# Three graph hops by Strassen's identity, with sums of adjacency quadrants made ahead of them and in hop one

## Chip, cores and metric

One core of one Trainium2 chip runs the whole kernel. The metric is the device time of one execution in microseconds (us), the median of several runs. Engines are named as in the profile: PE is TensorE (PEld its weight loads), DVE VectorE, ACT ScalarE, POOL GpSimd, SP the SyncE queue that issues most DMAs.

## What is computed

`x` is 4096 x 256, `adj` is a symmetric 4096 x 4096 matrix of zeros and ones. A graph attention layer comes first (twice the attention matrix is applied, with small layers and norms between), then a layernorm, and then the part that the change rewrites:

```python
out = x @ weight[0]
p = x
for idx in range(1, 4):
    p = adj @ p
    out = out + p @ weight[idx]
x = layernorm(x + out, axis=-1)
```

The kernel uses Horner's form: with W0 to W3 the weights (W0 with the identity added), z = x W3, then three times z = adj z + x Wk for k = 2, 1, 0, and a layernorm of the rows at the end. One `adj z` is a **hop**: 4096 x 4096 times 4096 x 256.

## The kernel before, in words

**Stages in time.** First application of the attention (0 to about 980 us): four blocks b (two halves of 2048 target nodes by two pairs of heads), each of 8 iterations j of four steps t, one step for 128 source nodes. Per step ACT makes a tanh and an exp of 128 x 4096 scores (`scores`, `exps`), DVE multiplies them by the mask in two halves (`mask_scores`, L1003), PE contracts them (`step`). Blocks 0 and 2 read the f32 adjacency, cast it to bytes on DVE (L1118) and store it (`read_adjacency`); blocks 1 and 3 read the bytes (`read_masks`, L303). SP spills the scores of every second step, 2 MB each (`spill`), and ACT waits for that spill before it uses the ring's slot again, four steps later. An encoder stage, the second application (to about 1520 us) and a decoder stage follow; none of them is touched. 

**The stage ahead of the hops** (about 1570 to 1692 us): for each of 8 chunks of 512 rows ACT applies a batch norm, DVE adds x (`add_x`) and takes row statistics (`row_variance`), PE turns the chunk (`turn`, 8 transposes) and multiplies it with the four weights (`row_products`, 16 matmuls of 512 columns for two row tiles), ACT keeps three products (L900) and the fourth, z, rounded to fp32r (L901), and DVE makes what the rounding left (`split`, L1305). POOL stores the products (L1442). PE waits for `split` of two tiles earlier before it reuses a bank.

**The hops** (1690 to 2387 us). z is held as two fp32r numbers, high part and rest (`q0`, `q1`: 128 x 32 tiles x 2 x 256), so that the adjacency, exact in fp32r, times both gives nearly f32 accuracy. In `hop_block` a block of 512 target rows is summed: `contract` takes the adjacency tile (128 x 128) as stationary operand and the 512 numbers of z (2 x 256) as moving one, over 32 source tiles and 4 row tiles, 128 matmuls per block, 8 blocks per hop. SP loads 256 KB of adjacency bytes into `adj8` (L436), ACT casts them to fp32r into `adjr` (L907, two buffers of 16 matmuls each). DVE's `hop_sums` adds high part, rest and `xw` (L1333, L1335) and makes the next hop's pair (L1339, L1341) or, in hop three, the layernorm; `ending` does the last block's in two halves (L1355 to L1377), while `contract_by_pairs` (L696) finishes the second half of the block. Every engine works its program in order, waits on semaphores are written by hand, and the hop loops are `Fori` loops.

## Time and profile before

| | |
|---|---|
| median of 3 runs | 2398.08 us (2394.34 to 2399.37) |
| the profiled execution's own time | 2397.01 us |
| its span (first to last instruction) | 2395.4 us |
| TensorE busy | 2125.2 us, 89% of the span |
| ScalarE busy | 1896.2 us, 79% |
| VectorE busy | 1311.7 us, 55% |
| DMA | 500.50 MB, mean 209 GB/s |

The profiled execution is one run of its own; its span leaves out 1.6 us around the first and last instruction. Busy shares are means over stages with different limits, so they are read by stage: the 40 slices of the page first, then windows of one stage, then single instructions in order of time.

### The profile page before, as it was taken

The page shows a single profiled execution, that of the slowest core. Times are in us where ns is not written, and L with a number is a line of the kernel's source. Part 1 is how long each engine was busy: PE and PEld are TensorE (multiplying, and loading weights), DVE is VectorE, ACT ScalarE, POOL GpSimd, SP SyncE. Part 2 cuts the span into 40 slices and gives each one's busy share as a digit, 9 for nine tenths or more (in the row PEclk, how much of TensorE's full clock was granted, in tenths as well). Part 3 has the DMA queues.
Part 4 walks back from the last instruction along what each step waited for, and adds up shares of the span by engine and source line. Part 5 has one row for each costly group of instructions (what it writes and reads, how often), then busy time and mean ns, then how long its engine had stood idle before and what let it go on. Part 6 is the DMA issues. An engine that isn't in the chain of part 4 may idle for free.

```text
span 2395.4 us, 27962 instructions
## 1 busy us (share of the span) xinstructions
PE 2125.2 (89%) x10020; PEld 1079.1 (45%) x10020; DVE 1311.7 (55%) x1263; ACT 1896.2 (79%) x1010; POOL 80.4 (3%) x105
## 2 busy tenths in 40 slices
PE   6998777777778777789999999979999999999998
PEld 2333222222222222343333333334788888888887
DVE  6887876688788766776767676643111111112222
ACT  7999999999999999869999999634555555555554
POOL 0000000000000000001010101011000000000000
PEclk8999999999999999999999999989999999999999
DMA  7999644489985445268998989323333323333333
GB/s 268 356 342 341 262 175 175 193 292 334 326 327 211 176 183 204 100 232 333 348 335 347 337 307 337 132 88 132 119 92 94 94 88 92 88 92 97 109 105 97
DMA packets 155334, 500.50 MB, mean 209 GB/s; under 512 B 11120, under 2 KB 89840, under 8 KB 128272
## 3 DMA queue, kind: packets, MB, share of 16 engines
q1 hardware_dynamic: 144960, 452.05, 52.5%
q0 software_dynamic: 8304, 33.04, 3.9%
q10 hardware_dynamic: 2016, 14.68, 1.7%
q8 instruction: 36, 0.59, 0.1%
q14 instruction: 18, 0.15, 0.0%
HBM read 327.69 MB, written 172.03 MB: 209 GB/s over the span
## 4 chain that ended last, share of the span: by engine, by line
PE 44%; ACT 27%; issue 15%; DVE 9%; DMA 3%; ACTq 0%; DVEq 0%; SPq 0%; POOL 0%; POOLq 0%
PE psA L683 15%; PE psB L683 14%; ACT ring L777 12%; ACT ring L754 9%; DVE ring L1003 6%; PE psA L539 6%; ACT ring L786 5%; PE psB L659 5%; PE psB L545 3%; DMA adj_scratch<-mask 1%; DMA scores_scratch<-ring 1%; PE psB L539 1%; PE psA L464 1%; DMA mask<-adj_scratch 0%; DVE hT L1047 0%
## 5 line engine op out<-in xcount | busy, mean ns | idle before, releaser
L1003 DVE TENSOR_TENSOR ring<-ring,mask 128x2048 f32<-128x2048 f32 x384 | 862.6, 2288 | 348.4 <-ACT ring L754 193.7
L539 PE MATMUL psA<-ring,lhs 128*64 128x512 f32 x3072 | 707.6, 606 | 209.0 <-DVE ring L1003 190.4
L777 ACT ACTIVATE ring<-f_rows,f_half 128x2048 f32<-128x2048 f32 x382 | 742.2, 1988 | 18.9 <-issue 6.2
L907 ACT ACTIVATE adjr<-adj 128x2048 fp32r<-128x2048 uint8 x192 | 368.1, 1918 | 325.4 <-PE psA L683 164.8
L539 PEld LDWEIGHTS psA<-ring,lhs 128*64 128x64 f32 x3072 | 235.9, 139 | 661.4 <-issue 587.4
L754 ACT ACTIVATE ring<-ring 128x4096 f32<-128x4096 f32 x128 | 461.0, 3601 | 0.0
L683 PE MATMUL psA<-q,adjr 128*128 128x512 f32 (+1 forms) x1536 | 350.5, 389 | 0.0
L683 PE MATMUL psB<-q,adjr 128*128 128x512 f32 (+1 forms) x1520 | 346.5, 389 | 0.0
L683 PEld LDWEIGHTS psA<-q,adjr 128*128 128x128 f32 x1536 | 288.3, 188 | 60.3 <-issue 0.5
L683 PEld LDWEIGHTS psB<-q,adjr 128*128 128x128 f32 x1520 | 285.3, 188 | 59.2
L545 PE MATMUL psB<-ring,ones 128*32 128x512 f32 x2048 | 246.2, 598 | 0.0
L539 PE MATMUL psB<-ring,lhs 128*64 128x512 f32 x1024 | 228.3, 598 | 12.8 <-DVE ring L1003 11.4
L786 ACT ACTIVATE ring<-ring 128x2048 f32<-128x2048 f32 x128 | 236.5, 1894 | 0.0
L1333 DVE TENSOR_TENSOR xw<-psA,xw 128x1024 f32<-128x1024 f32 x12 | 14.7, 1225 | 286.9 <-PE psA L683 286.9
L1333 DVE TENSOR_TENSOR xw<-psB,xw 128x1024 f32<-128x1024 f32 x11 | 13.5, 1225 | 259.5 <-PE psB L683 259.5
L539 PEld LDWEIGHTS psB<-ring,lhs 128*64 128x64 f32 x1024 | 79.0, 137 | 162.1 <-issue 144.0
L545 PEld LDWEIGHTS psB<-ring,ones 128*32 128x32 f32 x2048 | 53.4, 109 | 180.6 <-issue 180.6
L659 PE MATMUL psB<-hopw,yT 128*128 128x512 f32 x256 | 113.2, 601 | 0.0
L1415 POOL DMA_DIRECT2D mask<-adj_scratch x64 | 48.9, 764 | 1393.8 <-DVE ring L1003 1371.9
L900 ACT ACTIVATE products<-psB,row_rstd 128x768 f32<-128x768 f32 x32 | 28.8, 901 | 68.8 <-PE psB L659 68.8
L1118 DVE CAST mask<-mask 128x2048 uint8<-128x2048 f32 x64 | 78.1, 1221 | 7.5 <-DMA adj_scratch<-mask 6.6
L659 PEld LDWEIGHTS psB<-hopw,yT 128*128 128x128 f32 x256 | 48.8, 193 | 58.7 <-issue 58.1
(117 smaller groups left out, 756.4 us busy)
## 6 DMA issues: line engine op xcount, KB each, us to landing
scores_scratch<-ring SPq DMA_DIRECT2D x64, 2048.0 KB, 7.5
ring<-scores_scratch SPq DMA_DIRECT2D x64, 2048.0 KB, 9.1
mask<-in_adjT SPq DMA_DIRECT2D x64, 1024.0 KB, 8.5
adj<-adj_scratch SPq DMA_DIRECT2D x192, 256.0 KB, 2.6
adj_scratch<-mask SPq DMA_DIRECT2D x64, 256.0 KB, 8.7
mask<-adj_scratch SPq DMA_DIRECT2D x64, 256.0 KB, 3.1
mask<-adj_scratch POOLq DMA_DIRECT2D x64, 256.0 KB, 8.5
f_rows<-f_scratch ACTq DMA_DIRECT2D x14, 1024.0 KB, 8.5
```

Source lines behind the costliest of these rows:

```text
L539: mm = pe.matmul(acc[D * hh:D * hh + D, at], lhs[:, t, hh * D:(hh + 1) * D], ring[:, t, hh, at], start=first, stop=last, tile_position=(0, ...
L545: mm = pe.matmul(den[g:g + 32, k // 2 * BANK:(k // 2 + 1) * BANK], ones[:, 0:32], ring[:, t, hh, k * BANK:(k + 1) * BANK], start=first, st ...
L659: mm = pe.matmul(psB[:, at:at + BANK], yT[:, c, q, t * P:(t + 1) * P], hopw[:, q, half * BANK:(half + 1) * BANK], start=q == 0, stop=q == ...
L683: mm = pe.matmul(acc[:, m * BANK:(m + 1) * BANK], adjr[:, s, t, m * P:(m + 1) * P], src[:, ds(j, 1)].rearrange("p a k f -> p (a k f)"), st ...
L754: act.activation(both, both, ACT.Exp, scale=0.5).then_inc(exp_done[t], 1)
L777: act.activation(ring[:, t, hh], f1, ACT.Tanh, bias=f2_half[:, ds(j * STEPS + t, 1), 2 * q + hh], scale=0.5).then_inc(tanh_done[t], 1)
L786: act.activation(ring[:, t, hh], ring[:, t, hh], ACT.Exp, scale=0.5).then_inc(exp_done[t], 1)
L900: act.activation(products[c][:, t], src[:, 0:HOPS * F], ACT.Copy, scale=row_rstd[:, c, t:t + 1])
L907: act.activation(adjr[:, s].rearrange("p t x -> p (t x)"), adj8[:, s], ACT.Copy).then_inc(cast_done[s], 1)
L1003: dve.tensor_tensor(ring[:, t, hh], ring[:, t, hh], m, ALU.mult).then_inc(masked[t], 1)
L1118: dve.tensor_copy(mask8[:, t % 2], mask[:, t % 2]).then_inc(adj8_ready[t], 1)
L1415: pool.dma_start(mask8[:, t // 2].rearrange("p (h x) -> p h x", h=QUARTERS), at).then_inc(mask2_in[t // 2], 16)
```

## The change

**Seven products in place of eight.** adj is cut into quadrants of 2048 x 2048, z into quadrants of 2048 rows x 128 columns. A hop is seven products of a left operand (`LEFT`: a sum of adjacency quadrants, or one quadrant) and a right one (`RIGHT`: a quadrant of z, or a sum or difference of two). Each product is worked in four units (`QUARTERS`, 512 target nodes each): `multiply` issues 4 groups g x 4 tiles t x 2 (high part, rest) = 32 matmuls, in which z is now the stationary operand (128 x 128) and 512 columns of the adjacency are the moving one; both parts of z add up in one PSUM bank. The result is transposed (features x nodes). DVE's `add_unit` adds each unit to the quadrants of the result (`quads`), PE turns finished 128 x 512 pieces back (`turn_quads`, 4 transposes each, 16 pieces per hop, where `TURNS` says), and DVE's `write_row_tiles` adds `xw` and writes z.

**Casts.** `adjr` has four buffers, each of 8 matmuls; ACT casts groups 0 to 2 of a unit, DVE group 3. Where a sum of bytes has 1 added (`SHIFTED`), the cast takes it off.

**Sums of quadrants.** They are made as packed bytes, four per int32 word, and stored in DRAM. Three of the five (`sum_early`) are made by DVE in block 3 of the first application, one set of 128 x 2048 bytes in every second step, with four loads and three stores of 256 KB on SP's queue. The other two (`sum_quarters`, two xors and two adds per set) are made in the stage ahead of the hops (8 sets) and in hop one (8 sets, in units 1, 3, ... 15). DVE's `split` goes away; `mix_right`, `round_right` and `rest_right` make a right operand from z for each product.

**Order.** The loops of block 3 on SP and DVE, and all loops of the hops, are written out. The last rows' layernorm is done on ACT (`norm_rows`) for all but two tiles.

```diff
+LEFT = [0, (1, 1), 1, (0, 0), 2, 3, 4]
+RIGHT = [((0, 0),), ((1, 0), "subtract", (0, 0)), ((1, 1),), ((0, 1), "subtract", (1, 1)),
+         ((0, 0), "add", (1, 1)), ((1, 0), "add", (1, 1)), ((0, 0), "add", (0, 1))]
+SHIFTED = (5, 6)
+LAST_ADDED = ((5, 3), (1, 6))
+TURNS = [((5, 1, 3), (0, 0, 0)), ((5, 1, 3), (0, 1, 0)), ((5, 2, 3), (0, 0, 1)), ((5, 2, 3), (0, 1, 1)),
+         ((5, 3, 3), (0, 0, 2)), ((5, 3, 3), (0, 1, 2)), ((6, 0, 3), (0, 0, 3)), ((6, 0, 3), (0, 1, 3)),
+         ((6, 1, 3), (1, 0, 0)), ((6, 1, 3), (1, 1, 0)), ((6, 2, 3), (1, 0, 1)), ((6, 2, 3), (1, 1, 1)),
+         ((6, 3, 2), (1, 0, 2)), ((6, 3, 2), (1, 1, 2)), ((6, 3, 2), (1, 0, 3)), ((7, 0, 2), (1, 1, 3))]
...
+            def read_last_masks(b, j):
+                it = b * ITERS + j
+                for t in range(STEPS):
+                    ahead = t + 2 - STEPS * (t >= 2)
+                    sp.wait_ge(masked[t], 2 * it + 2)
+                    if t < 2 or j < ITERS - 1:
+                        load_mask(adj8_step(b // PAIRS, j + (t >= 2), ahead), ahead, t % 2)
+                    if t % 2:
+                        spill(it, t)
+                    else:
+                        q = 2 * j + t // 2
+                        if q:
+                            store_early(q - 1)
+                        for k in range(4):
+                            sp.dma_start(early_in[:, k], bytes_of(k // 2, k % 2, q // GROUPS, q % GROUPS)
+                                         ).then_inc(early_read, 16)
...
+            def load_quarters(q):
+                if q >= 2:
+                    sp.wait_ge(quarters_summed, halves_cast + 2 * (q - 1))
+                for k in range(4):
+                    sp.dma_start(quarter_in[:, q % 2, k], bytes_of(k // 2, k % 2, q // GROUPS, q % GROUPS)
+                                 ).then_inc(quarter_read[q % 2], 16)
+            def store_sums(q):
+                for k in range(2):
+                    sp.wait_ge(quarters_summed, halves_cast + 2 * q + k + 1)
+                    sp.dma_start(sums_dram[EARLY + k, q], sums8[k][:]).then_inc(sums_stored[EARLY + k], 16)
+            def load_left(n, p, c):
+                u = unit(n, p, c)
+                for g in range(GROUPS):
+                    if u:
+                        sp.wait_ge(cast_done[g], u + START)
+                    if isinstance(LEFT[p], int):
+                        if n == 0:
+                            sp.wait_ge(sums_stored[LEFT[p]], sums_before(LEFT[p]) + 16 * SUM_UNITS)
+                        at = sums_dram[LEFT[p], c * GROUPS + g]
+                    else:
+                        at = bytes_of(*LEFT[p], c, g)
+                    sp.dma_start(adj8[g][:], at).then_inc(mask_in[g], 16)
...
+            load_quarters(0)
+            load_quarters(1)
+            load_xT(2)
+            load_xT(3)
+            for q in range(CHUNKS):
+                store_sums(q)
+                load_quarters(q + 2)
+                if q + 4 < CHUNKS:
+                    load_xT(q + 4)
+                if q == CHUNKS - 3:
+                    load_left(0, 0, 0)
+            for k in range(2):
+                sp.wait_ge(prod_stored[k], 16 * CHUNKS // 2)
             for n in range(HOPS):
-                with sp.Fori(0, BLOCKS) as ib:
-                    for c in range(2):
-                        with sp.Fori(0, ITERS // 2) as jp:
-                            for s in range(2):
-                                sp.wait_ge(cast_done[s], n * APP + ib * ITERS + c * (ITERS // 2) + jp + START)
...
+                for p in range(PRODUCTS):
+                    for c in range(QUARTERS):
+                        if n or p or c:
+                            load_left(n, p, c)
+                        for q in range(CHUNKS, SUM_UNITS):
+                            if unit(n, p, c) == summed_at(q) + 3:
+                                store_sums(q)
+                                if q + 2 < SUM_UNITS:
+                                    load_quarters(q + 2)
+                        if p >= PRODUCTS - 2:
+                            load_xw(n, (p - PRODUCTS + 2) * QUARTERS + c)
...
+                    pe.wait_ge(prod_hi, tile - 1)
...
+            def turn_quads(n, after):
+                for i, (place, (rows, half, c)) in enumerate(TURNS):
+                    if place != after:
+                        continue
+                    r = n * len(TURNS) + i
+                    pe.wait_ge(unit_added, unit(n, LAST_ADDED[rows][half], c) + 1)
+                    if r >= 4:
+                        pe.wait_ge(z_written, r - 3)
+                    for t in range(CT):
+                        here = slice(c * BANK + t * P, c * BANK + (t + 1) * P)
+                        mm = pe.transpose(psB[:, (r % 4) * BANK + t * P:(r % 4) * BANK + (t + 1) * P],
+                                          quads[:, rows, half, here], ident[:])
+                    mm.then_inc(quads_turned, 1)
+            def multiply(n, p, c):
+                u = unit(n, p, c)
+                acc = psA[:, (u % 4) * BANK:(u % 4 + 1) * BANK]
+                if c == 0:
+                    pe.wait_ge(right_ready, n * PRODUCTS + p + 1)
+                if u >= 4:
+                    pe.wait_ge(unit_added, u - 3)
+                w = right[(n * PRODUCTS + p) % 2]
+                for g in range(GROUPS):
+                    pe.wait_ge(cast_done[g], u + 1 + START)
+                    for t in range(STEPS):
+                        for k in range(2):
+                            mm = pe.matmul(acc, w[:, g * STEPS + t, k], adjr[:, g, t], start=g + t + k == 0,
+                                           stop=g == GROUPS - 1 and t == STEPS - 1 and k == 1)
+                    mm.then_inc(hop_contracted[g], 1)
+                    if n and p == 0:
+                        turn_quads(n - 1, (PRODUCTS, c, g))
+                    turn_quads(n, (p, c, g))
+            for c in range(2):
+                pe.wait_ge(row_stats[c], CHUNKS // 2)
+            pe.wait_ge(prod_hi, NT)
             for n in range(HOPS):
-                if n:
-                    pe.wait_ge(hop_q, 2 * BLOCKS * n - 1)
-                final = n == HOPS - 1
...
+            def cast(n, p, c, g):
+                u = unit(n, p, c)
+                act.wait_ge(mask_in[g], masks_read + 16 * (u + 1))
+                act.wait_ge(hop_contracted[g], u + START)
+                act.activation(adjr[:, g].rearrange("p t x -> p (t x)"), adj8[g][:], ACT.Copy,
+                               bias=-1.0 if p in SHIFTED else 0.0).then_inc(cast_done[g], 1)
...
+            cast(0, 0, 0, 1)
+            cast(0, 0, 0, 2)
...
+            def sum_early(q):
+                a11, a12, a21, a22 = [early_in[:, k].bitcast(I32) for k in range(4)]
+                to = [tile[:].bitcast(I32) for tile in early8]
+                dve.wait_ge(early_read, halves_read + 16 * 4 * (q + 1))
+                for o in range(EARLY):
+                    dve.wait_ge(sums_stored[o], sums_before(o) + 16 * q)
+                dve.tensor_tensor(to[0], a21, a22, ALU.add).then_inc(early_summed, 1)
+                dve.tensor_tensor(to[2], a11, a22, ALU.add).then_inc(early_summed, 1)
+                dve.tensor_tensor(to[1], a11, a12, ALU.add).then_inc(early_summed, 1)
...
+            def sum_quarters(q):
+                a11, a12, a21, a22 = [quarter_in[:, q % 2, k].bitcast(I32) for k in range(4)]
+                to = [tile[:].bitcast(I32) for tile in sums8]
+                dve.wait_ge(quarter_read[q % 2], halves_read + 16 * 4 * (q // 2 + 1))
+                if q:
+                    for o in (3, 4):
+                        dve.wait_ge(sums_stored[o], 16 * q)
+                dve.tensor_scalar(to[0], a22, ONE_OF_EACH, None, ALU.bitwise_xor)
+                dve.tensor_scalar(to[1], a11, ONE_OF_EACH, None, ALU.bitwise_xor).then_inc(flipped, 1)
+                dve.wait_ge(flipped, halves_cast + q + 1)
+                dve.tensor_tensor(to[0], to[0], a12, ALU.add).then_inc(quarters_summed, 1)
+                dve.tensor_tensor(to[1], to[1], a21, ALU.add).then_inc(quarters_summed, 1)
...
+            def round_right(gp):
+                if gp >= 2:
+                    dve.wait_ge(hop_contracted[GROUPS - 1], QUARTERS * (gp - 1) + START)
+                src = right_source(gp)
+                dve.tensor_copy(right[gp % 2][:, :, 0], src).then_inc(right_hi, 1)
+            def rest_right(gp):
+                src = right_source(gp)
+                dve.wait_ge(right_hi, gp + 1)
+                dve.tensor_tensor(right[gp % 2][:, :, 1], src, right[gp % 2][:, :, 0].bitcast(F32), ALU.subtract
+                                  ).then_inc(right_ready, 1)
...
+                if ch == CHUNKS // 2 + 1:
+                    dve.wait_ge(prod_hi, HALF_T)
+                    round_right(0)
+                    rest_right(0)
...
+            def cast(u, p):
+                g = GROUPS - 1
+                dve.wait_ge(mask_in[g], masks_read + 16 * (u + 1))
+                dve.wait_ge(hop_contracted[g], u + START)
+                to = adjr[:, g].rearrange("p t x -> p (t x)")
+                if p in SHIFTED:
+                    dve.tensor_scalar(to, adj8[g][:], -1.0, None, ALU.add).then_inc(cast_done[g], 1)
                 else:
-                    layernorm(2 * ib + c, total, total, out_ready)
-            def ending():
...
+            def add_unit(u, part=slice(0, BANK), done=0):
+                p, c = u // QUARTERS % PRODUCTS, u % QUARTERS
+                new = psA[:, (u % 4) * BANK + part.start:(u % 4) * BANK + part.stop]
+                c11, c12, c21, c22 = [quads[:, k // 2, k % 2, c * BANK + part.start:c * BANK + part.stop] for k in range(4)]
+                dve.wait_ge(hop_contracted[GROUPS - 1], u + 1 + START)
+                dve.wait_ge(unit_added, u + done)
+                if p == 0:
+                    dve.tensor_copy(c21, new)
+                    ins = dve.tensor_copy(c22, new)
+                elif p == 1:
+                    dve.tensor_tensor(c21, c21, new, ALU.add)
+                    ins = dve.tensor_copy(c11, new)
...
-                if last:
-                    hop_sums(n, BLOCKS - 1, 0)
-                    ending()
+                for p in range(PRODUCTS):
+                    for c in range(QUARTERS):
+                        u, gp = unit(n, p, c), n * PRODUCTS + p
+                        cast(u, p)
+                        if u:
+                            add_unit(u - 1)
+                        if n == final:
+                            finish_rows()
+                        before = (p, c - 1, GROUPS - 1) if c else (p - 1, QUARTERS - 1, GROUPS - 1)
+                        write_rows(n, before)
+                        if n == final:
+                            rows_normal(before)
+                        if n and p == 0 and c == 1:
+                            write_rows(n - 1, (PRODUCTS, 0, GROUPS - 2))
+                        for q in range(CHUNKS, SUM_UNITS):
+                            if u == summed_at(q):
+                                sum_quarters(q)
+                        if gp + 1 < HOPS * PRODUCTS:
+                            at = c if gp else c - 1
+                            if at == 0:
+                                if gp == 0:
+                                    dve.wait_ge(prod_hi, NT)
+                                    for k in range(2):
+                                        dve.wait_ge(prod_stored[k], 16 * CHUNKS // 2)
+                                mix_right(gp + 1)
+                            elif at == 1:
+                                round_right(gp + 1)
+                            elif at == 2:
+                                rest_right(gp + 1)
...
+            u, end = HOPS * UNITS - 1, CHUNKS - 1
+            base = CHUNKS + 3 * end
+            turned_before = HOPS * len(TURNS) - 1
+            for k in range(2):
+                add_unit(u, slice(k * BANK // 2, (k + 1) * BANK // 2), k)
+            row_moments(end - 1)
+            dve.wait_ge(out_ready, end - 1)
+            for k in range(2):
+                pair = slice(2 * k, 2 * k + 2)
+                write_row_tiles(turned_before, (2 * k, 2 * k + 2), turned_before + k + 1, 3 * k)
+                if k == 0:
+                    row_shift(end - 1)
+                dve.wait_ge(z_written, turned_before + k + 1)
+                for t in (2 * k, 2 * k + 1):
+                    ins = dve.bn_stats(ln_stats[:, 1, t], rows_of[end][:, t])
+                ins.then_inc(ln_small_done, 1)
...
+            for k in range(2):
...
+            dve.wait_ge(ln_small_done, base + 6)
+            for t in (2, 3):
+                ins = dve.tensor_scalar(rows_of[end][:, t], rows_of[end][:, t], ln_small[:, 1, 1, t:t + 1],
+                                        ln_small[:, 1, 2, t:t + 1], ALU.mult, ALU.add)
+            ins.then_inc(ending_ready, 1)
```

## Rows read from the trace of the kernel before

**Rows 1.** The page: 40 slices of the span, in tenths
```profile
PE   6998777777778777789999999979999999999998
ACT  7999999999999999869999999634555555555554
```

**Rows 2.** Windows: busy us (instructions) of PE, PEld, DVE, ACT, POOL; clock, DMA share, GB/s
```profile
490.00:740.00 250.00, 190.41 (x1072) 56.45 (x1064) 206.87 (x144) 242.23 (x100) 0.00 (x0) 0.98 0.89 317
740.00:980.00 240.00, 186.94 (x1044) 57.03 (x1044) 168.77 (x110) 237.12 (x101) 1.68 (x2) 0.98 0.50 192
1575.00:1690.00 115.00, 115.00 (x309) 53.88 (x308) 35.52 (x100) 51.14 (x76) 13.62 (x15) 0.99 0.35 125
2000.00:2100.00 100.00, 100.00 (x443) 82.81 (x442) 15.96 (x15) 52.80 (x28) 0.00 (x0) 1.00 0.30 91
```

**Rows 3.** Timeline: the hops' first matmul, the last 16, and the last operation
```profile
1690.12 29.61 PE L683 MATMUL psA<-q,adjr 128*128 128x512 f32 x128
2383.24 3.79 PE L696 MATMUL psB<-q,adjr 128*128 128x512 f32 x16
2392.12 0.73 DVE L1377 TENSOR_SCALAR total<-total,ln_small 128x256 f32<-128x256 f32 x2
```

**Rows 4.** Timeline of PE: eight transposes and what follows them
```profile
1581.36 1.04 PE L649 MATMUL psA<-ident,yT 128*128 128x128 f32 x8
1582.23 13.90 PE L659 MATMUL psB<-hopw,yT 128*128 128x512 f32 x32
```

**Rows 5.** Groups by line: busy us, mean ns of one | idle before
```profile
L683 PE MATMUL psA<-q,adjr 128*128 x768 | 176.0, 389 | 0.0
L907 ACT ACTIVATE adjr<-adj 128x2048 fp32r<-128x2048 uint8 x190 | 364.4, 1918 | 325.4 <-PE psA L683 164.8 <-PE psB L683 160.6
L1118 DVE CAST mask<-mask 128x2048 uint8<-128x2048 f32 x64 | 78.1, 1221 | 7.5 <-DMA adj_scratch<-mask 6.6
L1339 DVE CAST q<-total 128x1024 f32 x16 | 11.1, 694 | 2.6 <-DVE total L1335 2.6
L1357 DVE TENSOR_TENSOR total<-psB,xw 128x512 f32<-128x512 f32 x2 | 1.4, 692 | 0.1
```

**Rows 6.** Timeline: the end of the stage ahead of the hops
```profile
1683.55 0.30 PEld L659 LDWEIGHTS psB<-hopw,yT 128*128 128x128 f32 x2 [0.59 <-DVE q L1305]
1691.52 0.47 ACT L901 ACTIVATE q<-psB,row_rstd 128x256 fp32r<-128x256 f32 x1
1692.28 0.75 POOL L1442 DMA_DIRECT2D xw_scratch<-products  x1 [12.98 <-ACT q L901]
```

**Rows 7.** DMA issues of the whole span: KB each, median us to landing
```profile
scores_scratch<-ring SPq DMA_DIRECT2D x64, 2048.0 KB, 7.5
...
adj<-adj_scratch SPq DMA_DIRECT2D x192, 256.0 KB, 2.6
adj_scratch<-mask SPq DMA_DIRECT2D x64, 256.0 KB, 8.7
xw_scratch<-products POOLq DMA_DIRECT2D x8, 1536.0 KB, 6.7
```

**Rows 8.** Timeline of PE: the same 16 matmuls before and after a pause
```profile
492.47 3.65 PE L539 MATMUL psA<-ring,lhs 128*64 128x512 f32 x16 [1.78 <-DVE ring L1003]
503.01 6.16 PE L539 MATMUL psA<-ring,lhs 128*64 128x512 f32 x16 [5.03 <-DVE inv_den L1065]
```

**Rows 9.** DVE's masks of a step, block 3; an ACT wait (total, times, longest), block 2
```profile
854.76 4.49 DVE L1003 TENSOR_TENSOR ring<-ring,mask 128x2048 f32<-128x2048 f32 x2 [2.66 <-ACT ring L754]
...
ACT ring L777 <- DMA scores_scratch<-ring: 5.2, 2, 4.7
```

**Rows 10.** Timeline: pieces of the last block's layernorm
```profile
2387.19 0.75 DVE L1360 BATCH_NORM_STATS2 ln_stats<-total 128x6 f32<-128x256 f32 x2
2387.98 0.25 DVE L1364 BATCH_NORM_AGGREGATE ln_mom<-ln_stats 128x2 f32<-128x6 f32 x2
...
2391.10 0.79 POOL L1461 TENSOR_TENSOR ln_small<-ln_small,minus_half 128x2 f32<-128x2 f32 x1 [1.87 <-DVE ln_small L1367]
```

More of the change, by code:

```diff
@@ L374, in _ @@
                         load_adj(half + 1, 0, t, t)
+                if b == BLOCKS - 1:
+                    for j in range(ITERS - 1):
+                        read_last_masks(b, j)
+                    store_inv(b - 1)
+                    read_last_masks(b, ITERS - 1)
+                    continue
                 body(b, 0, False)
@@ L420, in _, with load_xT @@
                 second(b, ITERS - 1)
-            sp.wait_ge(contracted[STEPS - 1], 2 * APP + START)
-            for ch in range(CHUNKS):
+            def load_xT(ch):
                 c = ch % 2
@@ L913, in _ @@
                 if ch == CHUNKS - 1:
-                    for s in range(2):
-                        cast(0, s)
+                    cast(0, 0, 0, 0)
                 keep_products(ch)
@@ L918, in _ @@
                     bn_apply(ch + 2)
+            cast(0, 0, 0, 1)
+            cast(0, 0, 0, 2)
             for n in range(HOPS):
-                with act.Fori(0 if n else 1, APP) as u:
-                    for s in range(2):
-                        cast(n * APP + u, s)
+                for p in range(PRODUCTS):
+                    for c in range(QUARTERS):
+                        for g in range(GROUPS - 1):
+                            if n or p or c:
+                                cast(n, p, c, g)
+                        if n == HOPS - 1 and unit(0, p, c) >= UNITS - 4:
+                            norm_rows(unit(0, p, c) - UNITS + 4)
+            for b in range(4, CHUNKS - 1):
+                norm_rows(b)
+            norm_rows(CHUNKS - 1, 0, 2)
         @block.vector
@@ L1150, in _ @@
                         part(b - 1)
+                    if b == BLOCKS - 1 and u % 2:
+                        sum_early(u // 2)
+                if b == BLOCKS - 1:
+                    for u in range(len(end_parts), NT):
+                        first(b, u // STEPS, u % STEPS)
+                        if u % 2:
+                            sum_early(u // 2)
+                    continue
                 with dve.Fori(len(end_parts) // STEPS, ITERS - 1) as j:
@@ new lines, in quadrant, with mix_right, right_source @@
+            def quadrant(rows, half):
+                return z[:, rows * HALF_T:(rows + 1) * HALF_T, half * P:(half + 1) * P]
+            def mix_right(gp):
+                spec = RIGHT[gp % PRODUCTS]
+                if len(spec) == 3:
+                    a, op, b = spec
+                    dve.tensor_tensor(mixed[:], quadrant(*a), quadrant(*b), ALU.add if op == "add" else ALU.subtract
+                                      ).then_inc(right_mixed, 1)
+            def right_source(gp):
+                spec = RIGHT[gp % PRODUCTS]
+                if len(spec) == 1:
+                    return quadrant(*spec[0])
+                dve.wait_ge(right_mixed, gp // PRODUCTS * 5 + sum(len(r) == 3 for r in RIGHT[:gp % PRODUCTS + 1]))
+                return mixed[:]
@@ new lines, in write_row_tiles @@
+            def write_row_tiles(r, tiles=(0, CT), count=None, bank=None):
+                n, i = r // len(TURNS), r % len(TURNS)
+                rows, half, c = TURNS[i][1]
+                pair = n * CHUNKS + rows * QUARTERS + c
+                a, b = tiles
+                bank = r % 4 if bank is None else bank
+                first, f = rows * HALF_T + c * CT, slice(half * P, (half + 1) * P)
+                dve.wait_ge(xw_in[pair % XW], 16 * (pair // XW + 1))
+                dve.wait_ge(quads_turned, count or r + 1)
+                dve.tensor_tensor(z[:, first + a:first + b, f],
+                                  psB[:, bank * BANK + a * P:bank * BANK + b * P].rearrange("p (t x) -> p t x", t=b - a),
+                                  xw[:, pair % XW, a:b, f], ALU.add).then_inc(z_written, 1)
@@ new lines, in _, with write_rows, rows_normal @@
+            final = HOPS - 1
+            gate = [0]
+            def write_rows(n, after):
+                done = False
+                for i, (place, (rows, half, c)) in enumerate(TURNS):
+                    if place == after:
+                        write_row_tiles(n * len(TURNS) + i)
+                        done = True
+                if done:
+                    dve.wait_ge(z_written, n * len(TURNS) + sum(place <= after for place, _ in TURNS))
+            def rows_normal(place):
+                for b in range(CHUNKS - 1):
+                    rows, c = b // QUARTERS, b % QUARTERS
+                    whole = max(at for at, (r, _, k) in TURNS if (r, k) == (rows, c))
+                    if whole == place:
+                        row_moments(b)
+                        gate[0] = b + 1
```

350 lines of the change are left out of this document (165 added, 185 removed).

## The prediction

> **What bounds the kernel now.** I read the 40 slices first, then windows of one stage, then single instructions. The slices [rows 1] show a first part (slices 0 to 15) in which ScalarE is at 9 tenths and TensorE at 7 to 8, and a last part, from slice 28 on, in which TensorE is at 9 in each slice while ScalarE is at 5. The windows say the same in us: in 100 us of a hop TensorE is busy for 100, ScalarE for 52.8 and VectorE for 16 [rows 2], and the stage ahead of the hops is all TensorE too (115.00 of 115). So in the last 700 us of the span only what TensorE does counts; in block 3 of the first application only ScalarE does (237 of 240 us), and VectorE has 71 us free there.
>
> The pace of TensorE in the hops comes from the starts of the first of 3072 matmuls, 1690.12, and of the 3057th, 2383.24 [rows 3]: 693.12 / 3056 = 0.2268 us each. The last 16 take 3.79 us; less one full length of 0.39 [rows 5] that is 3.40 for 15, 0.227 again. These are written out, not in a loop, and add four times in a row into one bank, so neither the unrolled form nor the longer sums in a bank should alter the pace. The last ends at 2387.03, and what follows it takes 2395.4 - 2387.03 = 8.4 us.
>
> **The change part by part**, against the profiled execution's 2397.0 us (1.1 below the median; 1.6 of it outside the span).
>
> *Matmuls.* A hop is now 7 products x 4 units x 32 = 896 matmuls of the same form (128x128 fp32r stationary, 512 columns moving) in place of 1024: 384 fewer in three hops, x 0.2268 = **-87.1 us**.
>
> *Transposes.* 47 pieces x 4 = 188 lie between the matmuls (the last four are in the ending). Eight transposes of the same form, between matmuls, start at 1581.36 and the next matmul starts at 1582.23 [rows 4]: 0.109 each, 188 x 0.109 = **+20.5**. Lower bound 128 columns at the hops' pace per column, 0.057 each, 10.7; upper bound a transpose's own length, 1.04 - 7 x 0.109 = 0.28, with nothing overlapped, 52. I take the row, since pieces come in pairs, eight transposes as there. The Trainium skill's page "TensorE: Matmul & The Clock Gate" (Part 4: PE-mode transpose) gives about 275 ns for a 128x128 transpose within a kernel; by that figure the term would be an estimated 51.7 and the sum 31 us higher. The trace has that as the length of one, but not as the spacing.
>
> *Start of the hops.* TensorE no longer waits for VectorE's `split` in the last chunk, where it lost 0.59 [rows 6]; nor does ScalarE do two casts ahead of the last chunk, only one. But TensorE now waits for the last product tile's evacuation, which ended at 1691.99 and will at 1691.4: first matmul at about 1691.5 against 1690.12, **+1.4** (0.5 to 2.5). ScalarE's casts of groups 1 and 2 start only then, 1.92 each [rows 5] against 1.81 of matmuls per group: **+0.2**.
>
> *Unit 1 waits for a store.* SP is moved behind `prod_stored` before it issues any adjacency load of unit 1. The last store of products is issued at 1692.28 [rows 6], about 1691.7 now, and lands 6.7 later [rows 7], at 1698.4. Then group 0 is loaded (2.6 to land) and cast (1.92): ready at 1702.9, while unit 0 ends at 1691.5 + 0.2 + 7.26 = 1699.0. TensorE stands for **+4.0** (2 to 7; no row has a lone store with loads around). After a pause of 5.03 the same 16 matmuls took 6.16 instead of 3.65 [rows 8], so the clock has to come back: **+2.5** (0 to 3).
>
> *VectorE in the hops.* Per unit (7.26 us of TensorE): the cast of group 3, nearest row the cast of 2048 elements the other way, 1.22 [rows 5], upper bound the two-input speed of the masks, 2.25 [rows 9]; one or two operations of 512 from PSUM, 0.69 each; in three of four units a step of the right operand, 2.25, 1.3 or 2.25. Per product that is 4.9 + 5.5 + 5.8 = 16.2 us, with the slow cast 20.4, of 29.0. This lies beside TensorE's work. ScalarE has 3 x 1.92 = 5.8 of 7.26 per unit, also beside it. The operands of the next hop are in time, since rows of z are written in units 5 and 6 in the order in which products 0 and 1 want them; by the same durations VectorE has added each unit before TensorE turns it.
>
> *Sums in hop one.* In odd units VectorE also waits until the former sums are stored, an issue that SP makes only after VectorE's cast of the same unit: 1.2, some 0.4 for the issue, 2.6 to land [rows 7]: 4.2 us into the unit, then two xors and two adds of 512 words, 2.0 to 2.8 (nearest row the 0.69 of 512 elements). In unit 3 the rest of the next right operand (2.25) comes behind that: done at about 9.3, **+2** on unit 4 (0 to 5), since it is needed at 7.26. In later odd units only the rounding (1.3) follows, and the rest has a unit of its own. SP's left loads of those units queue behind 1.5 MB of others: **+2** for the seven (0 to 8). What hides the rest is that group 3 is wanted only 5.4 us into a unit; were that cover gone, each odd unit would cost some 2 us more.
>
> *The stage ahead.* A chunk (32 matmuls, 8 transposes) takes TensorE about 14.6 us [rows 4]; VectorE is busy for 35.52 of 115, 4.5 per chunk [rows 2], sheds `split`, and gets 2 to 2.8, once 3.6 more for the first right operand. SP's added issues there are six of 256 KB per chunk, read or stored one chunk ahead. Hidden by TensorE's own work: **0**; without that cover, 0.5 to 1 per chunk.
>
> *Block 3.* VectorE is idle for 2.66 beside 4.49 of masks in each step of 7.3 us [rows 9] and gets three adds, 3 x 0.69 = 2.1, every second step: hidden. SP gets seven more issues per two steps, and the traffic rises from 192 GB/s by 29.4 MB in 240 us to about 315, what block 2 has [rows 2]. In block 2 ScalarE waited 5.2 us for spills [rows 9]. At the start of block 3 VectorE also ends block 2 (reciprocals) and will be up to 5 us late, and the spill of a slot with it. ScalarE comes back to a slot after four steps, 29.2 us; its own work on it takes one and a half (10.9), the masks 4.5, issue and landing of the spill 7.9 [rows 7]: about 5.9 us of slack, an estimate. **+3** (0 to 12).
>
> *The ending.* From the last matmul's end: VectorE finishes the turned rows (0.4), adds two halves (0.8), takes the moments of block 6 (twice 0.75 + 0.25, and 0.2), writes two tiles (0.4), waits for POOL's power on block 6 (to 4.6), then statistics 0.75, aggregate 0.25 and so on, again for the second pair, POOL's 0.79 [rows 10], the scaling 0.73 and the store, 2.55 from the last scaling's end to the span's [rows 3]: 12.0 in place of 8.4, **+3.6** (2 to 7). Before, a good half of the sums ran beside the last matmuls.
>
> Sum: -87.1 + 20.5 + 1.4 + 0.2 + 4.0 + 2.5 + 2 + 2 + 0 + 3 + 3.6 = **-47.9**: 2349.1 for an execution like the profiled one, and with 1.1 for the median **2350 us**, 2.0% faster. A measurement of this kernel can tell about 0.2% (5 us) from no change.
>
> **The rivals.** (1) *Dearer transposes*: if each is spaced by its own length, 0.28 in place of 0.109, 188 x 0.17 = +32, 2382. Against it stands the pace of [rows 4]; for it, that transposes between fp32r matmuls, each with a new weight load around it, are shown nowhere. (The page named above would have it so.) (2) *VectorE sets the pace in part of the hops*: with the slow cast, word operations at 1.4 each and stores that land late, odd units of hop one cost 2 us each and heavy units of products 5 and 6 about 0.3: +20, 2370. (3) *No stalls*: the store lands early, unit 4 and block 3 cost nothing: 2350 - 13 = 2337. (4) *Slower*: the loads close a loop. Each group has one byte buffer, so a cast frees it, SP loads it, and the next cast waits: 1.92 + landing per unit. Below a landing of 7.26 - 1.92 = 5.3 us TensorE does not notice; above it each of 84 units pays the difference, and at 5.3 + (47.9 + 4.8) / 84 = 5.9 us the kernel is slower by over 0.2%. Loads of 256 KB took 2.6 in the hops, but a store of that size 8.7 in a stretch above 300 GB/s [rows 7, 2]; at 8.7 the time would be 2350 + 84 x 3.4 = 2636. The hops' traffic will be about 150 GB/s (250 in hop one's odd units) against 91 now, far nearer the first row. (5) *Another pace of the matmuls*, as the operands' roles are swapped and 32 in a row add into one bank: 0.010 us more or less is 27 us, 2377 or 2323; only four in a row are shown.
>
> **How the numbers follow.** Forecast 0.66; dearer transposes 0.08; VectorE in part 0.10; no stalls 0.07; the load loop 0.04; another pace 0.05. The forecast's own bounds are 2350 - 12 and + 20, since the terms do not fail together. To hold 8 in 10 the range takes in the third case and most of the second: 2335 to 2373. Slower comes from the load loop and a remnant of the others, 0.05; within 0.2% 0.01; faster 0.94.
>
> **What would show it.** In the profile after: 2688 matmuls 0.227 apart; groups of eight transposes of 0.9 us; a pause of about 4 us at the start of unit 1 behind a cast, with a clock of 0.5 behind it; about 2 us at unit 4 behind the rest of the right operand; a first application that ends within 5 us of before; about 12 us behind the last matmul. The prediction is wrong if the pace differs, if TensorE waits for casts in most units, or if ScalarE waits in block 3 for more than 12 us.

## The result, and the profile after

The changed kernel took 2369.24 us (2365.11 to 2371.52), the kernel before 2398.72 in the same series: ratio 0.988, interval 0.986 to 0.990. That is 29 us less; the forecast was 48 less (2350, range 2335 to 2373). The profiled execution took 2370.22 with a span of 2368.5. I take it apart against the 2395.4 of before by where each stage begins and ends.

The page after, same slices as [rows 1], with DMA:

```profile
PE   6988887778777777689999999979989999999998
ACT  7999999999999999769999999944467767767777
GB/s 249 355 343 332 268 196 183 183 262 341 327 336 271 288 289 292 293 76 323 328 351 331 353 327 312 320 71 231 248 185 242 204 165 146 143 200 144 146 173 191
```

In tenths the shape is the same: ScalarE leads in the first part (block 3 apart, see below), TensorE in the last, with ScalarE now at 7 tenths there. Windows of the changed kernel, columns as in [rows 2]:

```profile
740.00:980.00 240.00, 185.24 (x990) 52.23 (x988) 185.94 (x150) 231.58 (x96) 0.00 (x0) 0.93 0.79 292
1720.00:1730.00 10.00, 6.85 (x18) 5.45 (x19) 5.79 (x8) 7.61 (x5) 0.00 (x0) 0.66 0.69 202
2000.00:2100.00 100.00, 100.00 (x447) 82.93 (x446) 52.03 (x53) 75.17 (x42) 0.00 (x0) 1.00 0.57 162
```

In a stretch of hop two TensorE is busy for 100 of 100 us at full clock, with VectorE at 52 and ScalarE at 75 beside it: there the change does what it should. In 240 us of block 3 ScalarE is busy for 231.58 where it had 237.12, and at the beginning of the hops TensorE stands still and runs at a lower clock.

The start of the hops in the timeline of TensorE, with what ended each pause:

```profile
1688.30 1.04 PE L794 MATMUL psA<-ident,yT 128*128 128x128 f32 x8
1689.18 20.77 PE L804 MATMUL psB<-hopw,yT 128*128 128x512 f32 x48
1711.46 7.54 PE L848 MATMUL psA<-adjr,right 128*128 128x512 f32 x32 [1.51 <-issue]
1723.15 24.71 PE L848 MATMUL psA<-adjr,right 128*128 128x512 f32 x96 [4.16 <-ACT adjr L1062]
1751.24 8.96 PE L848 MATMUL psA<-adjr,right 128*128 128x512 f32 x31 [3.38 <-DVE right L1530]
```

Unit 1's cast waits for its load, and SP issues that load only when the last store of products, issued by POOL, has landed 7.0 us later:

```profile
1711.54 0.75 POOL L1750 DMA_DIRECT2D xw_scratch<-products  x1 [12.29 <-ACT z L1042]
1718.53 10.76 SPq L547 DMA_DIRECT2D adj<-sums_scratch  x9
```

Unit 0 is done in 7.54, unit 1 waits 4.16 for that cast, units 1 to 3 take 24.71 where 95 x 0.2268 + 0.39 = 21.9 would do, unit 4 waits 3.38 for the right operand, and 31 matmuls then take 8.96 instead of 7.2.

But the first matmul comes at 1711.46, 21.3 us later than at 1690.12 before [rows 3]; only 2.0 of that arise behind the last `turn` (1711.46 - 1688.30 = 23.16, before 21.11). The rest is older. Block 3 shows in ScalarE's timeline. Before: the load of f1 rows that is issued in step 1 of the block, and the first copy after it:

```profile
731.38 0.82 ACTq L747 DMA_DIRECT2D f_rows<-f_scratch  x2
...
977.86 0.60 ACT L852 ACTIVATE inv_blk<-psB 128x512 f32<-128x512 f32 x1 [0.78 <-PE psB L567]
```

After:

```profile
734.31 0.81 ACTq L888 DMA_DIRECT2D f_rows<-f_scratch  x2
...
995.08 0.60 ACT L993 ACTIVATE inv_blk<-psB 128x512 f32<-128x512 f32 x1 [2.24 <-PE psB L712]
```

246.5 us have become 260.8: block 3 costs 14.3. ScalarE is idle for 1.9 of them before and for 14.9 after (windows of just these stretches, columns as in [rows 2]):

```profile
731.38:977.86 246.48, 191.32 (x1081) 57.27 (x1074) 172.59 (x113) 244.55 (x103) 1.68 (x2) 0.98 0.51 197
734.31:995.08 260.77, 200.99 (x1080) 57.22 (x1072) 199.28 (x160) 245.87 (x103) 1.69 (x2) 0.93 0.81 294
```

What VectorE waited for in it, from the waits (total, times, longest), and the group of the first early sum:

```profile
DVE early L1277 <- DMA early_in<-adj_scratch: 57.7, 14, 5.5
DVE ring L1167 <- ACT ring L895: 2.7, 1, 2.7
...
L1277 DVE CUSTOM_DVE_ANT_0 early<-early_in 128x1024 uint16<-128x1024 uint16 x16 | 11.0, 688 | 57.7 <-DMA early_in<-adj_scratch 57.7
```

Before, VectorE waited for ScalarE (2.66 in a step [rows 9]); now it waits for loads, 57.7 us in all, and for ScalarE hardly ever. So the bound of block 3 has changed. VectorE's and SP's timelines of two steps:

```profile
854.27 4.48 DVE L1167 TENSOR_TENSOR ring<-ring,mask 128x2048 f32<-128x2048 f32 x2
862.80 0.69 DVE L1277 CUSTOM_DVE_ANT_0 early<-early_in 128x1024 uint16<-128x1024 uint16 x1 [4.05 <-DMA early_in<-adj_scratch]
863.40 0.69 DVE L1278 CUSTOM_DVE_ANT_0 early<-early_in 128x1024 uint16<-128x1024 uint16 x1
864.01 0.68 DVE L1279 CUSTOM_DVE_ANT_0 early<-early_in 128x1024 uint16<-128x1024 uint16 x1
864.61 0.22 DVE L1175 COPY lhs<-values 128x128 f32<-128x128 f32 x1
864.75 4.49 DVE L1167 TENSOR_TENSOR ring<-ring,mask 128x2048 f32<-128x2048 f32 x2
...
854.66 1.51 SPq L439 DMA_DIRECT2D sums_scratch<-early  x3
856.22 2.27 SPq L432 DMA_DIRECT2D early_in<-adj_scratch  x4
858.78 0.38 SPq L363 DMA_DIRECT2D mask<-adj_scratch  x1
859.20 0.51 SPq L366 DMA_DIRECT2D scores_scratch<-ring  x1
869.26 0.38 SPq L363 DMA_DIRECT2D mask<-adj_scratch  x1
```

SP issues the stores and loads when the masks of an even step are done (854.2). VectorE goes straight on to the odd step, is done at 858.7, and waits for the last load until 862.8; then it sums and masks the next even step, to 869.2, where SP issues the next ones. That is a circle of 15.0 us, the next one 16, and ScalarE's two steps need 14.6. Of the 8.6 us from 854.2 to 862.8, SP's issues take 4.2 (to 858.49) and the landing of the last load 4.3.

The ending, from the last matmuls to VectorE's last scaling:

```profile
2354.91 2.10 PE L848 MATMUL psA<-adjr,right 128*128 128x512 f32 x8
2357.04 0.95 DVE L1584 TENSOR_TENSOR quads<-quads,psA 128x256 f32<-128x256 f32 x2 [0.57 <-PE psA L848]
2364.97 0.74 DVE L1695 TENSOR_SCALAR z<-z,ln_small 128x256 f32<-128x256 f32 x2
```

The last matmul ends at 2357.01, the span 11.5 later, against 8.4 before.

### The profile page after: what moved, and what is told of

Same layout as the page of the kernel before. It is cut to its first block, busy times and chain, and to the rows that moved or that the text cites. A ratio compares the mean times of both kernels' runs of the same rounds, so it can differ in the third digit from the quotient of the medians.

```text
span 2368.5 us, 26710 instructions
## 1 busy us (share of the span) xinstructions
PE 2085.6 (88%) x9828; PEld 1032.3 (44%) x9828; DVE 1577.6 (67%) x1559; ACT 2009.8 (85%) x1100; POOL 78.1 (3%) x98
## 4 chain that ended last, share of the span: by engine, by line
PE 39%; ACT 24%; issue 14%; DVE 12%; DMA 7%; SPq 3%; ACTq 0%; DVEq 0%; POOL 0%; POOLq 0%
PE psA L848 23%; ACT ring L918 12%; DVE ring L1167 8%; ACT ring L895 6%; ACT ring L927 5%; PE psA L684 5%; PE psB L804 5%; DMA early_in<-adj_scratch 3%; PE psB L690 2%; DMA adj_scratch<-mask 2%; DMA scores_scratch<-ring 1%; SPq L432 1%; PE psB L831 1%; SPq L439 1%; ACT adjr L1062 1%
## 5 line engine op out<-in xcount | busy, mean ns | idle before, releaser
L684 PE MATMUL psA<-ring,lhs 128*64 128x512 f32 x3072 | 722.0, 616 | 209.0 <-DVE ring L1167 189.9
L848 PE MATMUL psA<-adjr,right 128*128 128x512 f32 x2688 | 622.2, 392 | 9.9 <-ACT adjr L1062 4.6
L1062 ACT ACTIVATE adjr<-adj 128x2048 fp32r<-128x2048 uint8 x252 | 465.3, 1910 | 167.3 <-PE psA L848 139.1
L848 PEld LDWEIGHTS psA<-adjr,right 128*128 128x128 f32 x2688 | 505.3, 189 | 118.0 <-ACT adjr L1062 4.6
L1557 DVE CAST adjr<-adj 128x2048 fp32r<-128x2048 uint8 x60 | 73.5, 1225 | 181.0 <-PE psA L848 155.8
L1555 DVE TENSOR_SCALAR adjr<-adj 128x2048 fp32r<-128x2048 uint8 x24 | 29.4, 1227 | 87.6 <-PE psA L848 87.6
L1175 DVE COPY lhs<-values 128x128 f32 (+1 forms) x256 | 50.8, 219 | 3.3 <-issue 2.4
L1277 DVE CUSTOM_DVE_ANT_0 early<-early_in 128x1024 uint16<-128x1024 uint16 x16 | 11.0, 688 | 57.7 <-DMA early_in<-adj_scratch 57.7
```

The lines of the kernel that those rows point to most:

```text
L684: mm = pe.matmul(acc[D * hh:D * hh + D, at], lhs[:, t, hh * D:(hh + 1) * D], ring[:, t, hh, at], start=first, stop=last, tile_position=(0, ...
L848: mm = pe.matmul(acc, w[:, g * STEPS + t, k], adjr[:, g, t], start=g + t + k == 0, stop=g == GROUPS - 1 and t == STEPS - 1 and k == 1)
L1062: act.activation(adjr[:, g].rearrange("p t x -> p (t x)"), adj8[g][:], ACT.Copy, bias=-1.0 if p in SHIFTED else 0.0).then_inc(cast_done[g], 1)
L1175: dve.tensor_copy(lhs[:, t:t + 1], values[:, ds(j * STEPS + t, 1), q * P:(q + 1) * P]).then_inc(lhs_ready[t], 1)
L1557: dve.tensor_copy(to, adj8[g][:]).then_inc(cast_done[g], 1)
```

## Experiments

Each is an edit of the changed kernel. The kernel before took 2398.48 us beside the first four experiments and 2397.05 beside the last three, so differences across the two groups carry about 1.5 us more. "Block 3" below is measured between the two ScalarE rows shown above: 246.5 before, 260.8 after.

**Early loads sooner.** SP stores a set and loads the next one right after it is summed, one masked step earlier:

```diff
                     if t % 2:
                         spill(it, t)
+                        store_early(2 * j + t // 2)
+                        load_early(2 * j + t // 2 + 1)
-                    else:
-                        q = 2 * j + t // 2
-                        if q:
-                            store_early(q - 1)
-                        for k in range(4):
...
+                    elif j == 0 and t == 0:
+                        load_early(0)
```

> The changed kernel, but in block 3 SP stores the early sums and issues the four loads for the next set right after the former set is summed (odd step), not after the next step is masked. Same loads, stores and sums. Theory (a closed loop on VectorE: masks of step 2q, issue and landing of three stores and four loads about 8.6 to 9.5 us, sums 2.0, together 15 to 16 us for two steps against ScalarE's 14.6): VectorE's 57.7 us of waiting for early_in falls under 15 us, block 3 (255.5 us from its first tanh to the first copy of inv_blk; 241.2 in the kernel before) falls to 241 to 244, total about 11 to 14 us less, near 2357. Rival, the added traffic itself (292 GB/s): block 3 stays within 3 us of 255. Rival, VectorE's added work (33 us): the same, 250 or more.

Measured: 2350.17 us (2349.1 to 2351.18), 19 less than the changed kernel. Block 3 took 246.7 (730.75 to 977.49 in its profile), its full 14 us back, and VectorE waited for ScalarE again, and for `early_in` once, for 1.6 us:

```profile
854.74 4.49 DVE L1170 TENSOR_TENSOR ring<-ring,mask 128x2048 f32<-128x2048 f32 x2 [0.86 <-ACT ring L898]
859.14 0.22 DVE L1178 COPY lhs<-values 128x128 f32<-128x128 f32 x1
862.03 4.50 DVE L1170 TENSOR_TENSOR ring<-ring,mask 128x2048 f32<-128x2048 f32 x2 [2.66 <-ACT ring L898]
866.44 0.69 DVE L1280 CUSTOM_DVE_ANT_0 early<-early_in 128x1024 uint16<-128x1024 uint16 x1
```

```profile
740.00:980.00 240.00, 187.57 (x1044) 57.20 (x1044) 196.63 (x158) 236.62 (x100) 1.69 (x2) 0.98 0.84 314
```

(The first fence is its VectorE timeline, the second its window over block 3.) It moves the same bytes in less time, 314 GB/s, and VectorE is busy for more of the window, so neither the traffic nor VectorE's added work costs anything. Both rivals fall. The gain exceeds the 14 us of block 3 by 5. Between the two profiled executions 3.6 us lie before block 3, where the kernels are the same: the row in its step 1 stands at 730.75 here, 734.31 after, 731.38 before, and between 730.9 and 733.3 in all the other variants, so that much is scatter between executions. But the medians have another reason to differ by more than 14. In the three experiments below that leave block 3 as it is in the changed kernel, it took 263.8, 265.8 and 261.8 us, so its cost is 14 to 19 us and the profiled 14.3 is the least of the four; in the three kernels with the sooner loads it took 246.4 to 246.8.

**Loads ahead of stores.** The same step, the other order of issue:

```diff
                         if q:
-                            store_early(q - 1)
+                            sp.wait_ge(early_summed, halves_cast + EARLY * q)
                         for k in range(4):
...
+                        if q:
+                            store_early(q - 1)
```

> The changed kernel, but at each even step of block 3 SP issues the four loads of early_in ahead of the three stores of the former sums. Closed loop theory: the stores' issue (1.5 us) and part of their 0.75 MB leave the loop, two steps take 13.5 to 14.6, so block 3 falls to 241 to 247, a smaller or equal gain than with sooner loads; total 8 to 13 us less. Traffic or VectorE's work as the cause: nothing changes, since bytes and operations are the same.

Measured: 2367.06 us (2365.0 to 2368.84), block 3 262.3 (731.10 to 993.45): no gain. My expectation was wrong. Its waits say why:

```profile
DVE early L1279 <- DMA sums_scratch<-early: 57.9, 14, 5.4
```

`sum_early` also waits until the former sums are stored. Put behind the loads, the stores end the wait in their place, 57.9 us for 57.7. It is the landing of all seven transfers that is in the circle, and their order does not matter.

**Wait for the stored products later.** SP waits for them ahead of the first load of `xw`, not ahead of unit 1's adjacency loads:

```diff
-            for k in range(2):
-                sp.wait_ge(prod_stored[k], 16 * CHUNKS // 2)
             for n in range(HOPS):
...
                 elif r == 0:
                     sp.wait_ge(quarters_summed, halves_cast + 2 * SUM_UNITS)
+                    for k in range(2):
+                        sp.wait_ge(prod_stored[k], 16 * CHUNKS // 2)
```

> The changed kernel, but SP waits for the stored products only ahead of the first load of xw (unit 20), not ahead of the adjacency loads of unit 1. Theory: the pause of 4.2 us at unit 1 goes, and the low clock behind it (0.66 in 1720 to 1730, about 2 to 3 us), total 6 to 7 us less, near 2363. Rival: the pause stays since the load of unit 1 is late for another reason (traffic of the store, quarter loads ahead of it in the queue): under 2 us less.

Measured: 2363.12 us (2361.36 to 2364.66), 6 less, as expected. TensorE's timeline after the first matmul:

```profile
1712.98 9.35 PE L848 MATMUL psA<-adjr,right 128*128 128x512 f32 x40 [1.51 <-issue]
1722.79 20.30 PE L848 MATMUL psA<-adjr,right 128*128 128x512 f32 x88 [0.46 <-ACT adjr L1062]
1746.53 28.67 PE L848 MATMUL psA<-adjr,right 128*128 128x512 f32 x118 [3.44 <-DVE right L1530]
```

The pause of 4.16 is 0.46, and 88 matmuls take 20.30 (87 x 0.2268 + 0.39 = 20.1): the low clock is gone with the pause. Unit 4's wait is as it was.

**The rest ahead of the sums.** In unit 3 VectorE makes the rest of the right operand first:

```diff
-                            if u == summed_at(q):
+                            if u == summed_at(q) and u != 3:
                                 sum_quarters(q)
...
                                 rest_right(gp + 1)
+                        if u == 3:
+                            sum_quarters(CHUNKS + 1)
```

> The changed kernel, but in unit 3 VectorE makes the rest of product 1's right operand ahead of the waiting sum of quarters. Theory: the pause of 3.4 us at unit 4 goes and the lower clock behind it (1.8 us), total 4 to 5 us less, near 2365. Rival: the wait comes back later, since the sum of unit 3 ends later and VectorE's cast of unit 4 is late: under 2 us less.

Measured: 2364.54 us (2359.84 to 2371.02), 4.7 less, though with a wide scatter. (The profiled execution is the slowest of the four; block 3 took 265.8 in it.) The profile is clearer: the pause of 3.38 is gone,

```profile
1715.88 7.52 PE L848 MATMUL psA<-adjr,right 128*128 128x512 f32 x32 [1.51 <-issue]
1728.39 46.97 PE L848 MATMUL psA<-adjr,right 128*128 128x512 f32 x196 [4.99 <-ACT adjr L1062]
```

and 196 matmuls follow in one piece up to the window's end. It does not come back later: TensorE's other waits for a cast or an operand in the hops are 0.7 us or less each.

**First casts between row tiles.** ScalarE casts groups 1 and 2 of unit 0 between the last chunk's tiles, and TensorE does not wait for all products:

```diff
-            pe.wait_ge(prod_hi, NT)
...
                 for t in range(CT):
+                    if ch == CHUNKS - 1 and t in (1, 2):
+                        cast(0, 0, 0, t)
...
-            cast(0, 0, 0, 1)
-            cast(0, 0, 0, 2)
```

> The changed kernel, but ScalarE casts groups 1 and 2 of unit 0 between the last chunk's row tiles, and TensorE no longer waits for all products to be evacuated before the first matmul of the hops. Theory: the first matmul comes right behind the last product's (the 1.5 us pause goes), but unit 1 still waits for the stored products, so its pause grows from 4.2 to about 5.7 and the total stays within 1 us, near 2369. Rival: the pause at the start is a cost of its own: 1.5 us less.

Measured: 2365.84 us (2364.0 to 2369.38), 3.4 less; I expected none, and with the scatter above the total decides nothing. In the profile the 1.51 is gone and unit 1's pause is 4.82 instead of 4.16, not 5.7. From the start of the last products to unit 1 it is 1721.81 - 1688.93 = 32.9 where it was 34.0. These 1.1 us lie in the store that unit 1 waits for: POOL issues it at 1711.30, 22.4 behind the start of the last products as in the changed kernel, and SP issues unit 1's load at 1717.16, 5.9 later where it was 7.0. Over the other three kernels with this wait that took 6.9 to 7.8. So the pause at the start was not a cost of its own while unit 1 waited for the store; whether the edit or chance made the store land sooner is not shown.

**All four** (without the exchange of loads and stores).

> All four edits together: sooner early loads, the wait for stored products later, the rest of the right operand ahead of the sums in unit 3, first casts between tiles. Theory: costs are separate, so 2369 less 19 (early loads), 6 (store wait), 4.5 (unit 3), 1.5 (start, now that unit 1 does not wait): near 2338, 2.5% below the kernel before. Rival: unit 3 and unit 1 share one delay (loads of the first units late behind quarter loads and sums), total 2342 or more.

Measured: **2338.17 us** (2336.34 to 2339.72), ratio 0.9755 to the kernel before (0.9742 to 0.9768), 31 less than the changed kernel. It is the fastest here. Without unit 1's wait the edit at the start pays: the first matmul comes 21.1 behind the last `turn` (before 21.1, after 23.2). The hops run through but for small waits:

```profile
1691.67 78.59 PE L851 MATMUL psA<-adjr,right 128*128 128x512 f32 x344
1770.56 4.61 PE L851 MATMUL psA<-adjr,right 128*128 128x512 f32 x19 [0.30 <-DVE adjr L1559]
```

**Transposes twice.** All four, and each piece of `turn_quads` turned twice, to price the transposes:

```diff
-                    for t in range(CT):
+                    for t in (0, 1, 2, 3, 0, 1, 2, 3):
```

> As all four together, but TensorE issues each piece's four transposes twice (188 more, same result). Theory (0.11 us each between the hops' matmuls): 21 us more than all four together. Rival (0.28 us each, a transpose's own length): 52 us more.

Measured: 2357.09 us (2356.29 to 2358.58), 18.9 more for 188 transposes, 0.10 each. In the timelines of hop three, first with all four edits, then with the transposes doubled:

```profile
2305.79 1.03 PE L834 MATMUL psB<-ident,quads 128*128 128x128 f32 x8
2306.58 7.52 PE L851 MATMUL psA<-adjr,right 128*128 128x512 f32 x32
2313.94 1.03 PE L834 MATMUL psB<-ident,quads 128*128 128x128 f32 x8
```

```profile
2286.89 1.91 PE L834 MATMUL psB<-ident,quads 128*128 128x128 f32 x16
2288.55 7.52 PE L851 MATMUL psA<-adjr,right 128*128 128x512 f32 x32
2295.91 1.91 PE L834 MATMUL psB<-ident,quads 128*128 128x128 f32 x16
```

A unit with its transposes takes 8.15 us and 9.02: 0.87 for eight, 0.109 each. The hops of the two profiled executions differ by 21.9 us (631.9 and 653.9), 0.117 each. By any of the three the rival's 52 us is excluded.

## Why the prediction was right in direction and 19 us off in size

| term | predicted | in the profile after |
|---|---|---|
| 384 matmuls | -87.1 | -87.1 (same pace of 0.2268, see below) |
| transposes | +20.5 | +21 (8.15 - 7.26 = 0.89 per eight, with all four edits) |
| start of the hops, casts | +1.6 | +2.0 |
| unit 1 | +4.0, clock +2.5 | +4.2, +2.8 |
| unit 4 | +2 | +3.4, clock +1.8 |
| other waits in hop one | +2 | +0.9 |
| block 3 | +3 (0 to 12) | **+14.3** |
| ending | +3.6 | +3.1 |
| up to block 3, scatter | 0 | +2.9 |
| from block 3 to the last turn | 0 | +2.1 (see below) |

The right column sums to -28.6; the spans differ by -26.9, and 1.7 us in the hops are in no row that I can name.

**Right:** the bound, the mechanism and the large terms. The pace did not change with the operands' roles exchanged, all code unrolled and 32 matmuls in a row adding into one bank: with all four edits the hops take 631.9 (1691.67 to 2321.50 + 2.10), and less 2688 x 0.2268 and 0.3 of pause that leaves 22 for 188 transposes and their edges. So rival (5) is out. The transposes cost their spacing, not their length, so rival (1) is out too. The Trainium skill ("TensorE: Matmul & The Clock Gate", Part 4: PE-mode transpose) gives about 275 ns for a 128x128 transpose within a kernel. That is the length of one here as well (0.272 us for f32, in the profile after), but not what it costs in a stream, and the measurement decides. VectorE's cast of bytes took 1.225, the nearest row's price, so VectorE had room and rival (2) did not come about. Unit 1 waited for the store just as the step on SP's queue said, and the experiment that moved the wait got 6.1 us back for the 6.5 predicted.

**Wrong: the step "Block 3".** It put +3 (0 to 12) and the runs show 14.3 to 19.3. It said that three adds of 2.1 us fit into the 2.66 that VectorE is idle, and looked for the rest of the cost in traffic and in late spills at the start of the block. It counted SP's seven added issues as traffic only, and never asked when they are made and when VectorE comes for what they bring. At ScalarE's pace VectorE comes one step (7.3 us) after SP's issue, but the loads land after 8.6; with 1.9 for the sums the next masks are then about 0.5 us late (an estimate: 8.6 + 1.9 against 7.3 + 2.66). From there on the wait feeds itself: a late VectorE takes the odd step at once, comes 4.5 us after the issue, and waits for the rest. The circle is masks 4.5 and copy 0.2, issue and landing 8.6 to 9.5, sums 1.9, that is 15.0 to 16, and nothing ScalarE does shortens it. The masks, the adds and the step stood in the prediction, as did the mechanism, in rival (4), where a single byte buffer is loaded only after it is free; it was priced for the hops, where it did not bite (loads landed in 2.7), and not looked for in block 3. The late spills that it did price came to 3.8 us of ScalarE's waits, and to 0.4 with the sooner loads. How long the loads take from SP's first issue stood nowhere; the nearest rows were 2.6 for one load and 8.7 for one store. Loading one step sooner took the whole 14 us back, with the same bytes and the same work.

The prediction's own signs say the same: the first application ended 17 us later than before, not within 5, and ScalarE was idle for 14.9 us in block 3, above the 12 that it named as a sign of being wrong. So the total fell into the range although this step had failed. That it lies beside rival (2)'s 2370 is chance: VectorE's work in the hops did not cost the 20 us of that rival.

**Mis-sized:** unit 4 (3.4 and a lower clock behind it, in place of 2). The stored sums ended VectorE's wait later: SP issued the store at 1742.34, VectorE was free at 1743.1 in unit 3 and began the sum at 1746.90, 4.6 behind the issue where I had 3.0. I had allowed for a pause of 2 us without loss of clock; 31 matmuls behind the pause of 3.38 took 1.8 longer.

Of the 19 us between forecast and median, block 3 is 11, unit 4 is 3, and the rest is 2.9 of scatter ahead of block 3, the 2.1 behind it and small sums. The 2.1 is not mere scatter: from block 3 to the last `turn` it took 691.1 to 692.0 us in the kernel before and with the sooner loads, 693.2 to 694.0 in all five kernels with the late ones. What carries over there is not shown.

## What to carry to other kernels

Where a wait for a DMA is put into an engine with slack, draw the circle: what must that engine have done before the transfer is issued, and what does it do between issue and wait? If one turn of it takes longer than the pace of the engine that bounds, idle time does not hide it; issue the transfer as soon as its buffer is free rather than with the next convenient semaphore. Changing the order within the circle did nothing here; taking a step out of it did. A wait that is placed ahead of a whole loop for the sake of one later load (here SP's, for the stored products) is paid at the first iteration, and TensorE's pause cost again in clock.

## What was not expected of the hardware

- The int32 adds appear in the trace as an operation of their own on 16-bit halves, `CUSTOM_DVE_ANT_0` on 128x1024 uint16, 0.69 us each for 2 KB per partition; the xors stay int32 (128x512) at 0.42.
- TensorE's pauses of 4.16 and 3.38 us were each followed by a stretch below full clock (granted clock 0.66 in the 10 us around the first and 0.72 in 1751 to 1755 behind the second, between its levels of 1.2 and 2.4 GHz), worth 2.8 and 1.8 us more; the pause of 1.51 was not: the 32 matmuls behind it took 7.54, 0.1 more than at full pace.
- 256 KB loads landed in 2.7 us (median) in hops with 160 GB/s, against 2.6 in those with 90. In block 3, with 294 GB/s and four of them behind three stores, the median was 4.3.
